# Rebuilding the order of one unit of a fused attention and filter kernel

### Which function is being tuned?

```python
x = decoder_inputs
for i in range(L):                       # L = 4
    # _attention:
    q = einsum('bfd,dnh->bfnh', _norm(x), Wq) * H ** (-0.5)
    k = einsum('btd,dnh->btnh', src, Wk)
    v = einsum('btd,dnh->btnh', src, Wv)
    hbias = relu(dist[..., None] @ Wth + bth)        # 32 hidden values per (f, t)
    qs_bias = (hbias @ Wto + bto)[..., 0]
    w = softmax(einsum('btnh,bfnh->bnft', k, q) + bias + qs_bias[:, None], axis=-1)
    y = einsum('bfnh,nhd->bfd', einsum('bnft,btnh->bfnh', w, v), Wo)
    x = x + y
    y = relu(_norm(x) @ Wf1[i] + bf1[i]) @ Wf2[i] + bf2[i]   # 128 -> 512 -> 128
    x = x + y
```

### What was edited?

TensorE's step is written in a new order. The 8 + 8 score matmuls of unit i and the 8 + 8 apply matmuls of unit i-1 now follow each other directly; before, the four parts stood in four places of the step, with full-array work between them. Scores of the second octet of heads go to M0 and M1 and not to L0 and L1, values go to L1 and L0, the first octet's applies go to T0, and the output projection goes to O. All four turns of a unit are in that unit's own step; before, two of them were in the next step. The programs of ScalarE, VectorE and GpSimd are reordered to suit, with six places for bias terms in a step in place of five and the ReLUs three terms ahead. The amount of arithmetic is the same. In the diff, cut to its core, the excerpts of the steps of ScalarE, VectorE and GpSimd leave out the removed lines.

```diff
-Z_PLAN = plan([[1, 2, 2, 1, 0], [1, 2, 2, 1, 0], [1, 2, 2, 1, 0], [2, 2, 2, 0, 0]])
-TERM_PLAN = plan([[0, 2, 1, 1, 1], [1, 2, 1, 1, 1], [1, 2, 1, 1, 1], [1, 2, 2, 1, 1]])
-assert Z_PLAN[-1][-3][-1] == TERM_PLAN[-1][-1][-1] == VEC_K - 1 and POOL_K == 2 * GROUP
-
-START_Z = plan([[2, 3, 4, 2, 4]])[0]
-START_TERMS = plan([[2, 3, 4, 2, 4]])[0]
+TERMS_PER_STEP = VEC_K // GROUP
+Z_AHEAD = 3
+assert POOL_K == 2 * GROUP
+
+START_Z = plan([[2, 3, 3, 3, 2, 2]])[0]
+START_TERMS = plan([[2, 3, 3, 3, 2, 2]])[0]
 
 EARLY_STEPS = (1, 2)
-F_FIRST_PARTS = [[0, 1], [2, 3, 4], [5, 6], [7, 8, 9], [10, 11]]
+F_FIRST_PARTS = [[0, 1], [2, 3, 4], [5, 6], [7, 8], [9], [10, 11]]
...
+        S = [L[0], L[1], M0, M1]
+        OUT = [T[0], O]
...
-                wait(pe, scored, after(g, i, 4, 2 * octet - 1))
...
-                        last = mm(L[r][:, m * P:(m + 1) * P], qT[64 * r:64 * r + 64, s, j, :], kT[64 * r:64 * r + 64, s, j, :],
+                        last = mm(S[2 * octet + r][:, m * P:(m + 1) * P], qT[64 * r:64 * r + 64, s, j, :], kT[64 * r:64 * r + 64, s, j, :],
...
                 pe.wait_ge(normed, after(g, i, 4, c))
-                if c % 2:
-                    wait(pe, pT_even, after(g, i, 2, c // 2))
-                else:
-                    wait(pe, pT_odd, after(g, i, 2, c // 2 - 1))
...
-                wait(pe, o_kept, after(g, i, 2, octet - 1))
+                dst = OUT[octet]
...
-                        last = mm(O[64 * r:64 * r + 64, m * P:(m + 1) * P], v[:, i % 2, n * HD:(n + 1) * HD],
+                        last = mm(dst[64 * r:64 * r + 64, m * P:(m + 1) * P], v[:, i % 2, n * HD:(n + 1) * HD],
...
-                mm((M0 if a else M1)[:, :], ctxT_all[:, batch_of(g, i), :], wv_all[:, layer_of(g, i) % 2, a * 512:(a + 1) * 512],
+                mm((L[0] if a else L[1])[:, :], ctxT_all[:, batch_of(g, i), :], wv_all[:, layer_of(g, i) % 2, a * 512:(a + 1) * 512],
...
+            def heads_out(g, i):
+                pe.wait_ge(o_kept, after(g, i, 2, 1))
+                ws = weight(pe, w_o, g, i)
+                for j in range(PAIRS):
+                    last = mm(O[:, 0:P], oT[:, i % 2, j, :], wo_all[:, ws, j, :], start=j == 0, stop=j == PAIRS - 1)
+                last.then_inc(wo_done, 1)
...
+                if nxt:
+                    if there(g, i):
+                        wait(pe, q_kept[0], after(g, i, 1))
...
+                    keys(g, i + 1, 0)
+                if cur:
+                    wait(pe, v_kept[1], after(g, i, 1))
+                    wait(pe, v_kept[0], after(g, i, 1))
+                    scores(g, i, 0)
+                    if there(g, i + 1):
+                        wait(pe, k_kept[0], after(g, i + 1, 1))
...
+                    wait(pe, q_kept[1], after(g, i, 1))
+                    scores(g, i, 1)
...
+                    wait(pe, pT_odd, after(g, i - 1, 2, 1))
+                    apply(g, i - 1, 0)
+                    if there(g, i - 2):
+                        wait(pe, resid1, after(g, i - 2, 1))
...
+                    apply(g, i - 1, 1)
+                if nxt:
+                    if there(g, i - 3):
+                        wait(pe, resid2, after(g, i - 3, 1))
...
+                    turn_h(g, i + 1)
+                    if there(g, i):
+                        wait(pe, scored, after(g, i, 4, 1))
...
+                    values(g, i + 1, 0)
...
+                    if cur:
+                        if there(g, i + 1):
+                            wait(pe, hT_kept, after(g, i + 1, 1))
...
+                    turn_h2(g, i - 2)
+                if nxt:
+                    if there(g, i):
+                        wait(pe, scored, after(g, i, 4, 2))
...
+                    keys(g, i + 1, 1)
+                if cur:
+                    if there(g, i - 1):
+                        wait(pe, o_kept, after(g, i - 1, 2, 0))
...
+                    turn(g, i, 0)
+                if nxt:
+                    if there(g, i):
+                        wait(pe, scored, after(g, i, 4, 0))
...
+                    values(g, i + 1, 1)
...
                     if cur:
+                        if there(g, i):
+                            wait(pe, scored, after(g, i, 4, 3))
...
+                    filter_in(g, i - 2)
+                if nxt:
+                    wait(pe, k_kept[1], after(g, i + 1, 1))
+                    queries(g, i + 1, 0)
+                if cur:
+                    wait(pe, pT_even, after(g, i, 2, 0))
+                    turn(g, i, 1)
+                if prev:
+                    wait(pe, o_kept, after(g, i - 1, 2, 1))
+                    heads_out(g, i - 1)
+                if cur:
+                    wait(pe, pT_odd, after(g, i, 2, 0))
+                    turn(g, i, 2)
+                if old:
+                    wait(pe, h2T_kept, after(g, i - 2, 1))
+                    filter_out(g, i - 2)
+                if nxt:
+                    if there(g, i - 2):
+                        wait(pe, hid_kept, after(g, i - 2, 1))
...
                     queries(g, i + 1, 1)
                 if cur:
-                    apply(g, i, 0)
+                    wait(pe, pT_even, after(g, i, 2, 1))
+                    turn(g, i, 3)
...
-                elif there(g, GROUP):
-                    for k in Z_PLAN[i][q] if i < GROUP else ():
-                        relu(g + 1, k)
+                    for k in range(Z_AHEAD if q == TERMS_PER_STEP - 1 else 0):
+                        relu(1, k)
+                elif i < GROUP:
+                    n = i * TERMS_PER_STEP + q + Z_AHEAD
+                    if there(g + n // VEC_K, GROUP):
...
+                relus(g, i, 0)
+                if nxt:
+                    keep_k(g, i + 1)
+                relus(g, i, 1)
+                relus(g, i, 2)
+                if cur:
+                    exps(g, i, 0)
                 if prev:
+                    keep_o(g, i - 1, 0)
                 if cur:
                     exps(g, i, 1)
+                    exps(g, i, 2)
                 if prev:
                     keep_o(g, i - 1, 1)
                 if cur:
                     keep_turned(g, i, 0)
+                if nxt:
+                    keep_v(g, i + 1)
                 relus(g, i, 3)
+                if cur:
+                    exps(g, i, 3)
                 relus(g, i, 4)
+                if nxt:
+                    keep_q(g, i + 1)
+                if cur:
+                    keep_turned(g, i, 2)
+                relus(g, i, 5)
...
-                    for k in TERM_PLAN[i][q] if i < GROUP else ():
-                        term(g + 1, k)
+                    if i < GROUP:
+                        term(g + 1, i * TERMS_PER_STEP + q)
...
-                    last = vec.tensor_tensor_reduce(out=score[:, c, m, :], in0=L[c % 2][:, m * P:(m + 1) * P], in1=bias[:, i % GROUP, :],
+                    last = vec.tensor_tensor_reduce(out=score[:, c, m, :], in0=S[c][:, m * P:(m + 1) * P], in1=bias[:, i % GROUP, :],
...
+                far, nxt, cur, prev, old = there(g, i + 2), there(g, i + 1), there(g, i), there(g, i - 1), there(g, i - 2)
+
                 if nxt:
                     scale(g, i + 1, 0)
+                if cur:
+                    score_quad(g, i, 0)
+                if nxt:
                     normalise(g, i + 1, 0)
                 if cur:
+                    score_quad(g, i, 1)
+                    score_quad(g, i, 2)
+                    inverse(g, i, 0)
+                if nxt:
+                    keep_h(g, i + 1)
                 if g == 0 and i <= 0:
                     normalise_input(range(2 * GROUP, BATCHES) if i == 0 else range(GROUP, 2 * GROUP))
                 if cur:
+                    score_quad(g, i, 3)
+                if far:
+                    moments(g, i + 2, 0)
+                if old:
+                    keep_h2(g, i - 2)
+                terms(g, i, 0)
+                if cur:
+                    inverse(g, i, 1)
                 terms(g, i, 1)
+                if nxt:
+                    keep_k(g, i + 1)
+                    keep_v(g, i + 1)
+                if cur:
+                    inverse(g, i, 2)
                 if old:
+                    keep_hid(g, i - 2)
                 terms(g, i, 2)
                 if cur:
+                    keep_turned(g, i, 1)
+                terms(g, i, 3)
                 if prev:
+                    add_heads(g, i - 1)
+                if cur:
+                    inverse(g, i, 3)
+                terms(g, i, 4)
                 if prev:
                     moments(g, i - 1, 1)
+                terms(g, i, 5)
+                if old:
+                    add_filter(g, i - 2)
+                if nxt:
+                    keep_q(g, i + 1)
                 if prev:
                     scale(g, i - 1, 1)
                     normalise(g, i - 1, 1)
+                if cur:
+                    keep_turned(g, i, 3)
...
+                bias_too = 0 <= i < GROUP and there(g, GROUP)
```

(160 more changed lines are left out.)

126 lines of the change are left out of this document (21 added, 105 removed).

### What did one profiled run look like?

The page is one execution under the profiler, slowest core; times in us unless marked ns, Lnnn a source line. Parts: engine busy times, 40 slices in busy tenths (PEclk is TensorE's granted clock), DMA queues, the critical chain, the costliest instruction groups (busy, mean ns, idle before and its releaser), DMA issues.

```text
span 1288.4 us, 36240 instructions
## 1 busy us (share of the span) xinstructions
PE 1221.7 (95%) x11184; PEld 1017.2 (79%) x11184; DVE 1136.7 (88%) x4922; ACT 1060.2 (82%) x3353; POOL 740.4 (57%) x889
## 2 busy tenths in 40 slices
PE   1699999999999999999999999999999998899998
PEld 1488888888888888888888888888888887777775
DVE  4889999999999999999999999999999986588886
ACT  4698888888888888888888888888888866488886
POOL 3666666666666666666666666666666633011110
PEclk9799999999999999999999999999999999699999
DMA  7300000010100000011000000000000000000000
GB/s 219 110 2 2 2 3 2 2 33 19 36 2 2 2 3 2 18 35 36 2 2 3 2 2 2 2 2 2 2 2 2 2 2 2 1 8 8 8 8 10
DMA packets 21487, 19.32 MB, mean 15 GB/s; under 512 B 5928, under 2 KB 18096, under 8 KB 21168
## 3 DMA queue, kind: packets, MB, share of 16 engines
q1 hardware_dynamic: 21296, 17.00, 4.5%
HBM read 15.95 MB, written 1.05 MB: 13 GB/s over the span
## 4 chain that ended last, share of the span: by engine, by line
PE 30%; DVE 25%; ACT 22%; issue 21%; SPq 1%; DMA 1%; POOL 0%; ACTq 0%; DVEq 0%; POOLq 0%
ACT prob L690 14%; PE M L470 6%; DVE ACC L839 6%; PE O L443 5%; PE L L573 5%; DVE score L887 4%; DVE hid L963 3%; ACT relu_z L672 3%; DVE qT L1013 3%; PE M L647 2%; DVE st L907 2%; PE M L451 2%; ACT probT L697 2%; ACT oT L702 2%; DVE rs L916 2%
## 5 line engine op out<-in xcount | busy, mean ns | idle before, releaser
L690 ACT ACTIVATE prob<-score,nmax 128x128 f32<-128x128 f32 x1024 | 396.7, 392 | 100.5 <-DVE nmax L887 99.9
L1287 POOL TENSOR_TENSOR prob<-prob,rinv 128x512 f32<-128x512 f32 x256 | 266.7, 1042 | 214.7 <-DVE rinv L895 213.8
L672 ACT ACTIVATE relu_z<-dist_all,cst_all 128x512 f32<-128x512 f32 x386 | 296.0, 807 | 10.1 <-DMA dist_all<-in_fside_BxSxS 10.1
L839 DVE SCALAR_TENSOR_TENSOR ACC<-relu_z,cst_all,ACC 128x512 f32<-128x512 f32 x370 | 276.7, 748 | 8.8 <-ACT relu_z L672 5.1
L887 DVE CUSTOM_DVE_ANT_0 score<-L,bias 128x128 f32<-128x128 f32 x1024 | 234.3, 284 | 2.5 <-PE L L416 2.2
L690 ACT ACTIVATION_READ_ACCUMULATOR prob<-score,nmax 128x1 f32 x1024 | 195.3, 191 | 0.0
L429 PE MATMUL T<-ident,prob 128*128 128x128 f32 x1024 | 157.4, 276 | 1.7 <-POOL prob L1287 1.3
L443 PEld LDWEIGHTS O<-probT,v 128*64 128x64 f32 x2048 | 109.3, 136 | 59.1 <-issue 51.6
L470 PE MATMUL M<-wv_all,ctxT_all 128*128 128x512 f32 x256 | 145.3, 651 | 7.0 <-DVE hid L963 4.7
L1282 POOL TENSOR_TENSOR sd<-mv,half 128x1 f32<-128x1 f32 x128 | 70.5, 551 | 140.0 <-DVE mv L909 139.8
L416 PE MATMUL L<-kT,qT 64*128 64x128 f32 x2048 | 148.9, 285 | 0.0
(11 more groups left out here) (140 smaller groups left out, 2214.2 us busy)
## 6 DMA issues: line engine op xcount, KB each, us to landing
wk_all<-in_L_xattn_Wk SPq DMA_DIRECT2D x4, 512.0 KB, 4.5
wv_all<-in_L_xattn_Wv SPq DMA_DIRECT2D x4, 512.0 KB, 5.0
wq_all<-in_L_xattn_Wq SPq DMA_DIRECT2D x4, 512.0 KB, 5.4
wo_all<-in_L_xattn_Wo SPq DMA_DIRECT2D x4, 512.0 KB, 6.4
wf_all<-in_L_xattn_Wf SPq DMA_DIRECT2D x8, 256.0 KB, 4.8
mask_all<-in_mask_Bx1x1xS_ff SPq DMA_DIRECT2D x1, 1024.0 KB, 13.5
out<-outF SPq DMA_DIRECT2D x16, 64.0 KB, 1.5
dist_all<-in_fside_BxSxS SPq DMA_DIRECT2D x1, 768.0 KB, 7.4
```

The costliest lines, as they stand in the source:

```text
L672: nc.scalar.activation(relu_z[:, z_slot(g, k), :], dist_all[:, b:b + GROUP, :], ACT.Relu, bias=cst_all[:, l, C_BTH + k:C_BTH + k + 1], sca ...
L690: last = nc.scalar.activation(prob[:, c, m, :], score[:, c, m, :], ACT.Exp, bias=nmax[:, c, m:m + 1], scale=-1.0, accum_out=rsum[:, c, m:m ...
L839: vec.scalar_tensor_tensor(out=bias_acc[:, :], in0=relu_z[:, z_slot(g, k), :], scalar=w, in1=bias_acc[:, :], op0=ALU.mult, op1=ALU.add).th ...
L1287: gp.tensor_tensor(prob[:, c, :, :], prob[:, c, :, :], rinv[:, c, :].rearrange("p (m o) -> p m o", o=1).broadcast_to([P, 4, P]), ALU.mult) ...
```

### What were the times without the change?

| | before |
|---|---|
| time, median of 3 runs | 1291.16 us |
| the profiled execution | 1290.54 us |
| its span | 1288.4 us |
| TensorE (PE) busy | 1221.7 us, 95% |
| VectorE (DVE) busy | 1136.7 us, 88% |
| ScalarE (ACT) busy | 1060.2 us, 82% |
| GpSimd (POOL) busy | 740.4 us, 57% |
| mean granted TensorE clock | 0.984 |

### What was expected?

TensorE was taken as the bound. Of at most 0.9 us open per unit, about half is lost to waits; 0.35 to 0.4 us stays, times 64 about 24 us, giving 1267 us, range 1236 to 1305 us.

### Did it help?

The edit saved 4.9% of the run time.

The changed kernel takes 1226.74 us (median of 4 runs, 1222.52 to 1233.36); the kernel before took 1291.04 us beside it. The ratio is 0.951, with a 95% interval of 0.9486 to 0.9533: 64.3 us less.

What follows compares the result with a forecast made beforehand.

Steps and rivals of the forecast that it cites:

- What bounds the kernel: In the 64 units TensorE sets the time, busy 197.61 of 200 us at full clock, 16.2 us per unit.
- The price of a visit: TensorE's switches between full-array and half-array work: at most 0.33 us per visit, 1.0 us saved per unit.
- VectorE as a floor of 15.3 us: VectorE, busy 15.0 us per unit, needs about 15.3 with hand-offs, so at most 0.9 us is open.
- About half of the gain to be lost to these waits: Turns are ready 4 to 5 us after their scores; 0.35 to 0.4 us per unit of the saving stays.
- The way to the other side: The chain of exponentials, division, turn and copy paces the step: about 1320 us; chance 0.20 for slower by over 0.5%.

### Why was the prediction wrong?

**The cause of the measured outcome.** The prediction was 1267 us and the kernel took 1226.74. The scores and applies of a unit use half of TensorE's array. Before, they stood in four places of TensorE's step with full-array work between them; the change put them into one stretch, one visit in place of four. The step, one of 64 such units of work, went from 16.29 to 15.18 us. Of these 1.11 us, 0.99 are TensorE's own: that is how far the two orders lie apart where nothing makes TensorE wait (15.85 and 14.86 us for a step without waits, read with half the columns of VectorE's bias terms left out of both kernels). The other 0.12 us are shorter waits, 0.44 us per step before and 0.32 after. In whole kernels, the same two orders with that relief took 1259.25 and 1207.78 us, so 51.5 of the 64.3 us remain. The relief is not complete in the new order, which still waits 0.1 us per step (6 us), and the start and the end of the kernel give about 5 us back.

**What bounds the kernel: right in the main, not whole.** The prediction named TensorE, busy 197.61 of 200 us. That leaves 0.2 us per step idle, but cutting VectorE's work took 0.44 us off the step and 31.6 us off the old kernel. A matmul's end in the trace is modelled, so short waits look busy.

**The price of a visit: the sum right, its terms not.** The prediction read 0.33 us per visit from the old trace, 0.23 in the half-array part and 0.10 in the stretch behind it, and gave 1.0 us per unit if all of it belonged to the switch. The measured 0.99 us is that sum, but in part by luck. The half-array parts gave 0.35 us and not 3 x 0.23 = 0.69: the 0.23 had been read off the dearest of the four parts (1.12 us; the applies took 1.03), and in one stretch a part still takes 0.97 us against 0.89 for full-array work. The stretches behind gave 0.31 us, as read. The missing 0.32 us came from the stretches ahead of a visit, each 0.09 to 0.14 us longer, which the prediction had not counted. That borders cost time is shown directly: three full-array transposes put into the new half-array stretch cost 43.0 us more than the same three between full-array stretches.

The Trainium skill, "TensorEngine Tiling (Array Packing)", section "Tiling Modes", says: "Changing tiling mode (not just tile) drains the TensorE". The traces here agree with a cost at such borders, about 0.3 us for a visit there and back; that a drain is what costs it, they don't show. By that section's list the scores (64 rows) and the applies (64 columns) are also two modes. That would fit the kernel in which scores stood directly behind applies, where both parts kept their 1.02 and 1.09 us; in the long stretch, though, the border from scores to applies shows no step in the starts (0.99 us ahead of it, 1.00 us for the scores before), so this part stays open.

**VectorE as a floor of 15.3 us: wrong.** The prediction added 0.3 us of hand-offs to VectorE's 15.0 us of busy time. The new kernel's steps take 15.18 us on average, and the plain ones, three in four, in which VectorE does not finish a bias, 15.02 with VectorE busy 14.85 of them. Its instructions overlap at their ends (one starts at 616.24 us, the one before it ends at 616.32), and only 0.17 us of that step is idle. VectorE does cost something, 19.0 us as measured by cutting its work: 0.16 us in each plain step and 0.36 in the one step of four that also finishes a bias (15.56 to 15.20 us).

**"About half of the gain to be lost to these waits": the step that failed.** It took 0.6 us per unit out of the sum and made 24 us of what was 64. The chain of scores, exponentials, division and turn was priced at 4 to 5 us against 4 us of other matmuls, and that was taken as a loss. For the first of a unit's four quads the chain was priced right: in a plain step its division ended 4.55 us after its scores. The room was not: the first turn stood 4.91 us behind its scores. The prediction took this one price and this one room for all four; the other quads were divided 6.9 to 11.1 us after their scores, with 8.2 to 11.6 us of TensorE's other work in between, the rest of the half-array work, three sets of projections and the filter. All four divisions ended 0.36 to 1.24 us before their turns, and between 100 and 900 us TensorE never waited for one. ScalarE's waits for scores fell from 99.9 to 26.1 us in the whole kernel, and TensorE's waits fell by 0.12 us per step where the prediction had them grow by 0.6. The waits that stayed are for VectorE's copies and for the step with a bias, not for this chain.

**The way to the other side** (the chain paces the step, 1320 us) did not come about. Another chain did in a lesser edit: with only the second scores of the old kernel moved behind the applies, and nothing else reordered, VectorE waited 0.6 us per step for the filter and the kernel gained nothing (ratio 1.0015, 0.9999 to 1.0031), though the same edit saved 9.3 us once VectorE was relieved.

### What carries over to other kernels?

Count the borders between full-array and half-array matmuls on a busy TensorE, price one from start to start of the stretches ahead of it, in it and behind it, and take the sum at full value before arguing any of it away. To see whether a chain of other engines will hold up the new order, measure for every link the work that stands between, not only for the first. When a stretch is moved in one engine's program, look at its consumers in the other engines' programs: one merge alone was worth nothing because VectorE came to wait for the filter. How much of the 64.3 us the reordering of the other engines saved was not measured by itself. To learn how much a second busy engine holds back the first, cut its work in both kernels, and look at single steps: an average or a busy share does not show whether the relief is complete.

### What did the runs show of the hardware that was not expected?

A single full-array transpose took 0.11 us between full-array stretches and 0.26 us between two half-array ones. The four parts of half-array work took 3.89 us in one stretch and 4.24 us in four. A long matmul of 512 columns ahead of half-array work paid the most at the border: the pair of instructions for the values took 1.00 us there and 0.86 us with full-array work behind it. VectorE ran at 98.9% busy (14.85 of 15.02 us) in a plain step and cost TensorE only 0.16 us there (14.86 us with VectorE relieved). A busy row of 800.00 of 800 us stood beside steps all of one length, but one of 799.97 us beside steps of 14.86 and 15.20 us, so a full busy row did not rule out waits. Cutting VectorE's bias operation from 512 to 256 columns shortened it from 744 to 476 ns, not to half.
